# Inverse deviation of the last norm moved from GpSimd to ScalarE and VectorE, last tile's outputs on two engines

### What is the reference?

```python
def _layernorm(x, axis=-1, eps=1e-05):
    m = jnp.mean(x, axis=axis, keepdims=True)
    v = jnp.var(x, axis=axis, keepdims=True)
    return (x - m) / jnp.sqrt(v + eps)
...
    x = _layernorm(x + _L0_attn_ref(x, ...), axis=-1)
    x = _layernorm(x + _L0_ffn_ref(x, ...), axis=-1)
```

### What does the change do?

ScalarE takes the root of variance plus eps (`deviation`), with its table asked for ahead of the stage. VectorE inverts it and computes the shift (`invert`), for tile i - 1 between the sum and the moments of tile i. VectorE's addition of eps (in this norm) and GpSimd's power go, so that GpSimd only adds x1. ScalarE takes the root of the next tile between the third and the fourth block of a tile. In the last tile ScalarE writes the first block and VectorE the other three, each with a store of its own.

```diff
+BY_SCALAR = 1
...
+        eps = sb("eps", [P, 1])
+        y_dev = sb("y_dev", [P, TILES, BPT])
...
         @block.sync
...
-            for i in range(TILES):
+            for i in range(TILES - 1):
                 sp.wait_ge(y_done, i + 1)
                 sp.dma_start(ov[0, i], y_out[:, i]).then_inc(out_stored[i], 16)
+            sp.wait_ge(y_rest_done, 1)
+            sp.dma_start(ov[0, TILES - 1][:, BY_SCALAR:BPT], y_out[:, TILES - 1, BY_SCALAR:BPT]).then_inc(out_stored[TILES - 1], 16)
+            sp.wait_ge(y_done, TILES)
+            sp.dma_start(ov[0, TILES - 1][:, 0:BY_SCALAR], y_out[:, TILES - 1, 0:BY_SCALAR]).then_inc(out_stored[TILES - 1], 16)
             for i in range(TILES):
-                sp.wait_ge(out_stored[i], 16)
+                sp.wait_ge(out_stored[i], 32 if is_last(i) else 16)
...
         @block.gpsimd
...
-            add_x1(0)
             for i in range(TILES):
-                if i + 1 < TILES:
-                    add_x1(i + 1)
-                inv_sqrt(TILES + i)
+                add_x1(i)
...
         @block.scalar
...
-            for i in range(TILES):
+            nc.scalar.activation(act_scratch[:], eps[:], ACT.Sqrt)
+
+            def deviation(i):
+                act.wait_ge(var_done, TILES + i + 1)
+                nc.scalar.activation(y_dev[:, i], mv[:, i, :, 1], ACT.Sqrt, bias=eps[:, 0:1]).then_inc(y_dev_done, 1)
+
+            def normalize(i, b):
+
+                return nc.scalar.activation(y_out[:, i, b, :], y_in[:, i, b, 0:D], ACT.Identity, scale=rstd[:, i, b:b + 1], bias=shift_by[:, i, b:b + 1])
+
+            deviation(0)
+            for i in range(TILES - 1):
                 act.wait_ge(shift_done, i + 1)
-                for b in range(BPT):
-                    last = nc.scalar.activation(y_out[:, i, b, :], y_in[:, i, b, 0:D], ACT.Identity, scale=rstd[:, i, b:b + 1], bias=shift_by[:, i, b:b + 1])
-                last.then_inc(y_done, 1)
+                for b in range(BPT - 1):
+                    normalize(i, b)
+                deviation(i + 1)
+                normalize(i, BPT - 1).then_inc(y_done, 1)
+            act.wait_ge(shift_done, TILES)
+            for b in range(BY_SCALAR):
+                last = normalize(TILES - 1, b)
+            last.then_inc(y_done, 1)
...
         @block.vector
...
-                link(last)
-                V.tensor_scalar(var_eps[:, w], mv[:, w, :, 1], EPS, None, ALU.add).then_inc(var_done, 1)
+                if n >= TILES:
+                    last.then_inc(var_done, 1)
+                else:
+                    link(last)
+                    V.tensor_scalar(var_eps[:, w], mv[:, w, :, 1], EPS, None, ALU.add).then_inc(var_done, 1)
...
-            for i in range(TILES + 1):
-                if i < TILES:
-                    total = y_in[:, i, :, 0:D]
-                    dve.wait_ge(x1_added, i + 1)
-                    link(V.tensor_tensor(total, total, y_in[:, i, :, D:2 * D], ALU.add))
-                    moments(TILES + i, total)
+            def invert(i):
+
+                dve.wait_ge(y_dev_done, i + 1)
+                V.reciprocal(rstd[:, i], y_dev[:, i]).then_inc(rstd_done, 1)
+                dve.wait_ge(rstd_done, TILES + i + 1)
+                V.scalar_tensor_tensor(out=shift_by[:, i], in0=mv[:, i, :, 0], scalar=-1.0, in1=rstd[:, i],
+                                       op0=ALU.mult, op1=ALU.mult).then_inc(shift_done, 1)
+
+            for i in range(TILES):
+                total = y_in[:, i, :, 0:D]
+                dve.wait_ge(x1_added, i + 1)
+                link(V.tensor_tensor(total, total, y_in[:, i, :, D:2 * D], ALU.add))
                 if i:
-                    dve.wait_ge(rstd_done, TILES + i)
-                    V.scalar_tensor_tensor(out=shift_by[:, i - 1], in0=mv[:, i - 1, :, 0], scalar=-1.0, in1=rstd[:, i - 1],
-                                           op0=ALU.mult, op1=ALU.mult).then_inc(shift_done, 1)
+                    invert(i - 1)
+                moments(TILES + i, total)
+            invert(TILES - 1)
+            for b in range(BY_SCALAR, BPT):
+                last = V.tensor_scalar(y_out[:, TILES - 1, b, :], total[:, b, :], mv[:, TILES - 1, b, 0:1], rstd[:, TILES - 1, b:b + 1],
+                                       ALU.subtract, ALU.mult)
+            last.then_inc(y_rest_done, 1)
```

More of the change, by code:

```diff
@@ L384, in build @@
         y_loaded = [sem(f"y_loaded{i}") for i in range(TILES)]
-        var_done, rstd_done = sem("var_done"), sem("rstd_done")
+        var_done, rstd_done, y_dev_done, y_rest_done = sem("var_done"), sem("rstd_done"), sem("y_dev_done"), sem("y_rest_done")
         y_done, x1_added, shift_done = sem("y_done"), sem("x1_added"), sem("shift_done")
@@ L553, in constants @@
                 nc.gpsimd.memset(minus_half[:], -0.5)
+                nc.gpsimd.memset(eps[:], EPS)
                 nc.gpsimd.memset(routed[:], 0.0).then_inc(pool_const, 1)
```

### Where does the old version spend its time?

The page is one execution under the profiler, slowest core; times in us unless marked ns, Lnnn a source line. Parts: engine busy times, 40 slices in busy tenths (PEclk is TensorE's granted clock), DMA queues, the critical chain, the costliest instruction groups (busy, mean ns, idle before and its releaser), DMA issues.

```text
span 668.0 us, 12307 instructions
## 1 busy us (share of the span) xinstructions
PE 575.2 (86%) x4158; PEld 283.1 (42%) x4158; DVE 480.7 (72%) x1094; ACT 377.6 (57%) x852; POOL 163.3 (24%) x250
## 2 busy tenths in 40 slices
PE   5779789999899999999999998999999506999940
PEld 3335344444344343343333342333332306999940
DVE  6968878888989788989888889889600262555525
ACT  2234337666567566676777666667799222444413
POOL 5635014100340100430000000700000032555545
PEclk9869999999999999999999999999999856999985
DMA  5532004010121001020101000100000012222233
GB/s 170 170 98 83 24 10 133 6 52 19 34 83 33 21 8 45 6 80 2 51 2 52 0 2 1 34 2 0 1 2 1 1 54 58 65 59 67 61 113 100
DMA packets 35209, 30.08 MB, mean 45 GB/s; under 512 B 4370, under 2 KB 32988, under 8 KB 35148
## 3 DMA queue, kind: packets, MB, share of 16 engines
q1 hardware_dynamic: 30336, 22.86, 11.8%
q0 software_dynamic: 2272, 4.72, 2.2%
q10 hardware_dynamic: 2540, 1.72, 0.9%
HBM read 12.80 MB, written 6.85 MB: 29 GB/s over the span
## 4 chain that ended last, share of the span: by engine, by line
PE 50%; issue 15%; DVE 14%; POOL 9%; SPq 5%; DMA 4%; ACT 2%; POOLq 0%; ACTq 0%; DVEq 0%
PE bank L1231 15%; PE scoresT L1211 13%; PE bank L1146 10%; DVE mpart L899 8%; POOL expert_rows L658 6%; PE scoresT L1146 5%; SPq L427 2%; PE scoresT L1213 1%; DMA QA<-pro 1%; DMA xres<-in_L_attn_x 1%; POOL probs L651 1%; PE bank L1148 1%; POOL routed_rows L608 1%; DVE stats L913 1%; SPq L436 1%
## 5 line engine op out<-in xcount | busy, mean ns | idle before, releaser
L746 ACT ACTIVATE probs<-scoresT 128x512 f32<-128x512 f32 (+3 forms) x640 | 297.4, 540 | 135.0 <-PE scoresT L1211 67.2
L899 DVE TENSOR_REDUCE mpart<-bank 128x1 f32<-128x512 f32 (+3 forms) x432 | 248.8, 605 | 35.8 <-PE bank L1148 20.3
L1211 PE MATMUL scoresT<-QA,KA 110*128 110x512 bf16 (+3 forms) x640 | 214.6, 351 | 2.7 <-ACT probs L746 2.3
L1146 PE MATMUL bank<-KA,QA 107*128 107x512 bf16 (+3 forms) x432 | 152.4, 357 | 15.7 <-DVE mpart L899 10.4
L1231 PE MATMUL bank<-probs,vaug 128*9 128x512 f32 (+3 forms) x1280 | 146.9, 531 | 0.1
L899 DVE TENSOR_REDUCE mpart<-scoresT 128x1 f32<-128x512 f32 (+1 forms) x208 | 125.9, 605 | 15.1 <-PE scoresT L1148 9.3
L1211 PEld LDWEIGHTS scoresT<-QA,KA 110*128 110x128 bf16 x640 | 62.0, 98 | 98.0 <-ACT probs L746 61.6
L1146 PE MATMUL scoresT<-KA,QA 107*128 107x512 bf16 (+1 forms) x208 | 73.7, 355 | 5.0 <-DVE mpart L899 4.7
L1146 PEld LDWEIGHTS bank<-KA,QA 107*128 107x128 bf16 x432 | 42.5, 99 | 80.6 <-DVE mpart L899 57.2
L586 POOL CAST msplit<-negm 128x16 bf16<-128x16 f32 x16 | 3.1, 196 | 271.0 <-DVE negm L906 271.0
L1290 PE MATMUL scoresT<-probs,late_use 128*128 128x128 f32 (+1 forms) x468 | 64.0, 279 | 0.4 <-ACT probs L795 0.4
(11 more groups left out here) (153 smaller groups left out, 484.7 us busy)
## 6 DMA issues: line engine op xcount, KB each, us to landing
KA<-late_use SPq DMA_DIRECT2D x27, 128.0 KB
QA<-pro SPq DMA_DIRECT2D x108, 32.0 KB
pro<-in_L_ffn_w SPq DMA_DIRECT2D x16, 176.0 KB, 2.5
probs<-routed_rows SPq DMA_DIRECT2D x39, 66.0 KB
pro<-const_cos_sin SPq DMA_DIRECT2D x8, 256.0 KB
pro<-expert_rows SPq DMA_DIRECT2D x4, 512.0 KB, 5.6
QA<-pro SPq DMA_DIRECT2D x18, 64.0 KB
xres<-in_L_attn_x SPq DMA_DIRECT2D x4, 256.0 KB, 7.2
```

The source lines that it names most:

```text
L746: nc.scalar.activation(probs[:, t % 2, hh, q0:QT], st[:, st_bank(m), q0:QT], ACT.Exp, scale=SCALE).then_inc(exp_done, 1)
L899: V.tensor_reduce(mpart[:, n % 4, c, bb * G + hh:bb * G + hh + 1], max_bank(k)[:, 0:w], X, ALU.max).then_inc(max_read, 1)
L1146: last = M.matmul(dst[:, 0:w], QA[0:SPAN, h, bb * P:(bb + 1) * P], KA[0:SPAN, h, c * QT:c * QT + w], start=True, stop=True)
L1211: last = M.matmul(dst[:, q0:QT], KA[0:ROWS, h, bass.ts(kb, P)], QA[0:ROWS, h, q0:QT], start=True, stop=True)
```

### What were the times without the change?

| | |
|---|---|
| time, median of 3 runs | 670.58 us (669.36 to 673.69) |
| time of the profiled execution | 669.87 us |
| its span in the profile | 668.0 us |
| last stage, from the first load's issue to the span's end | 645.4 to 668.0 us |
| first tile loaded; GpSimd's first addition | 649.4 us; 649.49 us |
| last operation of a compute engine ends | 664.11 us |
| VectorE busy from 649.4 to 661.95 us | 9.70 of 12.55 us |
| GpSimd busy in the same stretch | 10.77 of 12.55 us |
| ScalarE busy in the same stretch | 4.31 of 12.55 us |

### What did the forecast say?

The end was taken as bound by VectorE's way to the last moments, the step to the shift, and the outputs, plus a fixed 3.9 us; gains of 2.65 us took 670.58 to 667.8 us, 8 in 10 between 665.9 and 669.6.

### Faster or slower?

The edit hardly moved the run time (-0.46%).

| | before | after |
|---|---|---|
| time, median of 20 runs each | 672.17 us | 669.16 us |
| ratio of the two, 95% interval | | 0.9954 (0.9936 to 0.9973) |
| time of the profiled execution | 669.87 us | 666.13 us |
| its span | 668.0 us | 664.3 us |

The kernel became faster by half a per cent, about 3 us. Of the 3.7 us between the two profiled spans, 1.2 us lie ahead of the last stage: GpSimd's first addition starts at 649.49 us before and at 648.25 us after. The stage itself, from there to the end of the span, went from 18.5 to 16.05 us. All that follows is counted in this stage.

The account below looks back on a forecast made before the run.

Parts of the forecast that it names:

- the way to the last tile's moments: VectorE in the last stage: three eps additions go, three inversions of about 0.35 us come in; about 0.7 us won.
- the stretch behind the last output: From the last output to the kernel's end: 3.9 us, claimed to stay, since the stores are small; no gain counted.
- the step from moments to shift: Last tile: 1.45 us with GpSimd's power becomes about 0.65 us with root, reciprocal and shift; 0.8 us won.
- the outputs on two engines: Last tile's outputs: VectorE writes three blocks in 0.84 us, ScalarE one beside them, instead of 2.0 us; 1.15 us won.
- no table reloads: ScalarE, last stage: rival of two 1.28 us loads per tile between root and Identity, about 674 us; held unlikely.

### Why was the prediction right, and which of its steps were not?

The forecast was 667.8 us, 2.8 us less than the first three runs had given, "within 1%"; the change measured 0.9954, about 3.1 us less (1.8 to 4.3), at 669.16 us. The time, the size and the sign are right. The 2.8 us are 0.1 more than the forecast's own sum of 2.65 (670.58 less 2.65 is 667.93), and the three runs it starts from gave 1.6 us less than 20 runs of the same kernel do (672.17 us). Two steps missed, in opposite directions, and nearly cancelled: the way to the last tile's moments gave 1.1 us less than forecast, and the stretch behind the last output 0.9 us more. That the size fits is luck, all the more as the forecast summed a way through VectorE, ScalarE and the stores, while the end of the kernel before belonged to GpSimd. In all, the last stage, from GpSimd's first addition to the end of the span, was forecast to shrink by 2.65 us and shrank by 2.46 (18.51 to 16.05). The stage's start moved too, by 1.2 us between the two profiled executions, in work that the change doesn't touch.

**The main cause of the gain** is that GpSimd is done with its last operation at 654.25 us instead of 661.92 us (7.7 us earlier, of which 1.2 us is the earlier start of the last stage). GpSimd's closing drain takes 5.9 us. In the kernel before it ended at 667.8 us, 5.9 us behind the last power and 1.3 us after SyncE had seen the last store land (666.5 us): the end of the kernel belonged to GpSimd, not to the stores. This was shown three ways. With nothing but the last tile's outputs split over two engines, the last store was there 0.5 us earlier in the stage, the stage stayed at 18.6 us and the time was 1.0001 of the kernel before. With nothing but the root on ScalarE and the inversion on VectorE the last output came 0.6 us earlier in the stage, but the stage was 1.7 us shorter and the time 0.9978. And with everything of the change in place, but GpSimd kept until the last shift, by a 0.10 us memset or by a bare wait, the stage was back at 18.5 and 18.65 us and the time at 0.9995 and 0.9998. Of the 2.46 us that the stage gained, about 1.1 are SyncE's wait for the drain, gone, and 1.36 are the last store seen earlier in the stage (15.65 us instead of 17.0), which counts only because the drain no longer ends later.

**Missed: the 3.9 us from the last output to the end "stay".** The prediction left them as they were and took them for the stores' time. They were 3.9 us before and 2.97 us after, a gain of 0.92 us that it hadn't counted. In the kernel before, the last store was issued at 664.1 us and landed 2.3 us later. SyncE was at its closing branch at 666.5 us; from there it took 0.4 us to the end in the changed kernel, where it waits for nobody. That makes 2.8 us, and the other 1.1 us of the 3.9 were the wait for GpSimd. It could be read before: 664.1 plus 2.3 is 666.4 us, and the span ended at 668.0. An end that the last transfer doesn't explain has another owner.

**Missed: VectorE reaches the last tile's moments 0.7 us earlier.** The forecast took the additions of eps away (1.78 us in three tiles), put three inversions in (0.35 us each) and had no term for what GpSimd would do in the gaps. VectorE reached them 0.44 us later (11.58 us into the stage instead of 11.14). The operation that adds eps went, as forecast, and the pace in the undisturbed tiles did rise: from one sum to the next 2.19 us instead of 2.83. But without the power between them GpSimd's additions run back to back, from 649.75 to 654.25 us, and they hold up VectorE's second sum (1.66 us instead of 0.66) and its first shift (0.89 instead of 0.16). From the second sum to the third it takes 3.90 us, where it took 2.87. With two of the additions left out this distance was 2.17 us and the stage 1.7 us shorter. The prediction had read the collision from the 0.78 us of the eps operation, but took it for that operation's own trouble and let it go with it. The Trainium skill, GPSIMD Engine Reference, section Specifications, says that GpSimd's SBUF interfaces are shared with VectorE and that instructions in a two-port mode, or with two SBUF inputs, contend. By that, the trace agrees: the sum and the shift have two inputs each and were held, while the statistics (0.87 us for four) and the reciprocal (0.18 us) kept their durations beside GpSimd. The eps addition of the kernel before has one input and was held too (0.78 us instead of 0.17); whether it ran in a two-port mode no run shows.

**Right: the step from moments to shift, 0.8 us.** It went from 1.48 to 0.73 us (forecast 1.45 to 0.65). The root took 0.30 us by its record and released the reciprocal after 0.33.

**Right: the outputs on two engines, 1.15 us.** From shift to last output it went from 2.0 to 0.77 us, with 0.85 us for VectorE's three blocks (forecast 0.84). What the prediction did not see is that the term is worth nothing by itself: with the outputs split and nothing else changed the time did not move. It counted only because GpSimd had been released.

**Right: no table reloads.** The strongest case against the change was that ScalarE reloads its table between root and Identity, two loads of 1.28 us in each tile; there is one, at 641.3 us, while ScalarE waits for the stage.

### What carries over to other kernels?

Before summing a chain at a kernel's end, check that its last link explains the end: last issue plus landing against the end of the span, and each engine's closing DRAIN beside it. Here GpSimd's drain was over 5.9 us after its last operation, and some 6 us behind a last wait, so in this kernel GpSimd must be done some 6 us before the last store lands, or it sets the end; the work to take from it first is the last. And when an engine is relieved of one operation, look at what moves up into the gap: here its neighbouring additions closed up and held VectorE's two-input operations for 1.0 and 0.7 us.

### What did the runs show of the hardware?

- GpSimd's closing DRAIN ended 5.9 us after its last operation, whether that was a power (661.92 to 667.8), an addition (654.25 to 660.15) or a 0.10 us memset (662.33 to 668.2), and took 5.88 us behind a bare wait. SyncE's took 13 ns, and VectorE's at most 0.97 us, begun while its last operations still ran. What GpSimd's drain does in that time, and whether it depends on the indirect DMAs that this kernel issues from GpSimd, is not shown. The Trainium skill, VectorE: DVE Perf Modes, section The DRAIN you can't avoid, gives the drains of the preamble and the postamble as a constant of about 12 ns on all five engines; the trace agrees for SyncE and not for GpSimd, where 5.9 us is measured.
- A VectorE operation with two inputs that started during a GpSimd addition was held until that addition ended, not slowed by a share of it. The shift of 0.16 us took 0.89 us and ended at 654.27 us, GpSimd at 654.25. The sum of 0.66 us took 1.66 us and ended at 653.14 us, 0.56 us behind the addition that it had started in (652.58 us), so that all but about 0.1 us of it (an estimate: 0.66 less 0.56) came after that addition. The reciprocal before the shift, 0.18 us, ran in the middle of GpSimd's next addition unhindered.
- The holding goes both ways: a GpSimd operation that started during one of VectorE's sums took longer too, the addition 1.61 and 1.56 us instead of 1.26, and the power in the kernel before 1.42 to 1.49 us instead of 1.01.
